# One kernel for cross-attention and an iterated feed-forward: a root for each of the first four batches, and the last group's output projection moved ahead of seven gate chunks

**Profiler page.** One profiled execution on the slowest core, in us unless ns is written; L12 is line 12 of the kernel. 1 busy time (PEld: TensorE's weight loads), 2 busy tenths in 40 slices (PEclk: granted clock), 3 DMA queues, 4 the chain that ended last, 5 costly groups with the idle time before them and its releaser, 6 DMA issues.

```text
span 422.6 us, 7962 instructions
## 1 busy us (share of the span) xinstructions
PE 372.2 (88%) x3026; PEld 286.0 (68%) x3026; DVE 265.8 (63%) x503; ACT 170.5 (40%) x364; POOL 132.5 (31%) x128
## 2 busy tenths in 40 slices
PE   1979999999999999999999998799889999985451
PEld 0668768689779789779789877799844554453230
DVE  1574999715998254999153999922764254227996
ACT  1254545532444331454431355440122212219893
POOL 1101445410443020435020343710251430226875
PEclk9979999999999999999999999899989999995555
DMA  7964004000001000002000002008790000100333
GB/s 224 319 155 98 0 2 172 1 2 2 0 18 54 2 2 0 0 0 70 0 0 0 2 2 101 0 2 327 279 396 3 2 0 2 41 0 19 98 86 109
DMA packets 6562, 27.36 MB, mean 65 GB/s; under 512 B 1158, under 2 KB 1286, under 8 KB 5246
## 3 DMA queue, kind: packets, MB, share of 16 engines
q1 hardware_dynamic: 6526, 26.90, 19.0%
HBM read 23.58 MB, written 3.28 MB: 64 GB/s over the span
## 4 chain that ended last, share of the span: by engine, by line
PE 64%; DVE 24%; issue 6%; ACT 4%; DMA 1%; POOL 0%; DVEq 0%; ACTq 0%; POOLq 0%
PE ps_mm L456 37%; PE ps_mm L800 5%; PE ps_heads L852 3%; PE ps_heads L828 3%; PE ps_heads L588 3%; DVE probs_t L1391 3%; DVE probs_t L1381 3%; DVE kv_arena L1383 2%; PE ps_pv L602 2%; DVE normed L1285 2%; DVE kv_arena L1724 2%; PE ps_heads L574 2%; ACT c_arena L1226 2%; DVE normed L1436 1%; PE ps_pv L814 1%
## 5 line engine op out<-in xcount | busy, mean ns | idle before, releaser
L1784 POOL TENSOR_TENSOR kv_arena<-kv_arena,probs_t 100x720 f32<-100x720 f32 x32 | 45.2, 1413 | 90.0 <-DVE probs_t L1396 88.9
L1010 ACT ACTIVATE kv_arena<-kv_arena 100x720 f32<-100x720 f32 x32 | 25.7, 802 | 64.3 <-DVE kv_arena L1383 64.3
L456 PE MATMUL ps_mm<-c_arena,wkv_arena 128*128 128x360 f32 x128 | 42.2, 471 | 0.0
L1752 POOL TENSOR_TENSOR ctx_l<-c_arena,ctx_h 128x360 fp32r<-128x360 f32 x16 | 14.2, 893 | 76.1 <-ACT ctx_h L988 76.1
L456 PEld LDWEIGHTS ps_mm<-c_arena,wkv_arena 128*128 128x128 f32 x128 | 23.2, 190 | 11.5 <-issue 0.9
L951 ACT ACTIVATE t_arena<-ps_mm,half_gate_b 128x400 f32<-128x400 f32 x16 | 9.5, 593 | 52.9 <-PE ps_mm L456 30.3
L1381 DVE TENSOR_REDUCE probs_t<-ps_heads 100x8 f32<-100x720 f32 x32 | 28.9, 902 | 2.9 <-PE ps_heads L574 2.7
L1019 ACT ACTIVATE kv_arena<-ps_heads 90x800 f32<-90x800 f32 x32 | 26.6, 832 | 9.2 <-PE ps_heads L588 9.1
L588 PE MATMUL ps_heads<-ident,kv_arena 100*90 100x100 f32 x256 | 28.0, 253 | 2.1 <-DVE kv_arena L1383 2.1
L1383 DVE TENSOR_TENSOR kv_arena<-ps_heads,probs_t 100x720 f32<-100x720 f32 x32 | 29.0, 908 | 1.1
L588 PEld LDWEIGHTS ps_heads<-ident,kv_arena 100*90 100x90 f32 x256 | 24.4, 126 | 7.9 <-issue 4.5
(11 more groups left out here) (192 smaller groups left out, 912.7 us busy)
## 6 DMA issues: line engine op xcount, KB each, us to landing
w_arena<-in_d SPq DMA_DIRECT2D x1, 4096.0 KB, 13.4
kv_arena<-in_d SPq DMA_DIRECT2D x1, 4096.0 KB, 14.8
out<-kv_arena SPq DMA_DIRECT2D x16, 200.0 KB
c_arena<-in_ctx_tail SPq DMA_DIRECT2D x4, 720.0 KB, 6.1
x<-in_x SPq DMA_DIRECT2D x1, 2400.0 KB
wkv_arena<-in_wk SPq DMA_DIRECT2D x1, 1024.0 KB, 5.0
a_arena<-in_wq SPq DMA_DIRECT2D x1, 1024.0 KB, 10.3
stage<-in_wv SPq DMA_DIRECT2D x1, 1024.0 KB, 9.6
```

The costliest lines, as they stand in the source:

```text
L456: mm = pe.matmul(bank[0:rows, 0:cols], lhs, rhs, start=(n == 0), stop=(n == len(mats) - 1))
L1010: act.activation(w, w, ACT.Exp, scale=SCALE).then_inc(raised, 1)
L1752: pool.tensor_tensor(ctx_l[c % 2][:, :, 0:rows], raw, ctx_h[c % 2][:, :, 0:rows].bitcast(F32), ALU.subtract).then_inc(ctx_low_made, 1)
L1784: pool.tensor_tensor(w, w, inv, ALU.mult).then_inc(divided, 1)
```

**Starting point.**

| | before |
|---|---|
| time, median of 3 | 420.86 us |
| profiled execution: its time, its span | 424.39 us, 422.6 us |
| TensorE busy (share of the span) | 372.2 us (88%) |
| VectorE, ScalarE, GpSimd busy | 265.8, 170.5, 132.5 us |
| mean granted TensorE clock | 0.934 of full speed |
| TensorE on the chain that ended last | 64% |
| statistics of one batch at L1414 (a round of two VectorE instructions) | 1.0 us |
| a root of four batches on GpSimd | 1.0 us |
| normalisations L1436, median and longest of 16 | 0.538 us, 3.835 us |
| TensorE waits between 256 and 272 us | 1.44 us (L588), 2.18 us (L627) |

**Task.**

```python
h = layernorm(x); h = rmsnorm(h, norm_w)
q, k, v = h @ wq.T, ctx @ wk.T, ctx @ wv.T              # 16 heads of 32
out = softmax(mask(q k^T * scale)) v @ wo.T
x = x + sigmoid(h @ wg.T) * out
y = layernorm(x)
thought = layer_norm(y)[:, -1, :] @ agg_w + agg_b        # the last row of each batch
for _ in range(4):
    t = gelu(layer_norm(thought) @ d1_w + d1_b)
    thought = thought + (t @ d2_w + d2_b)
gate = sigmoid(y @ gate_w + gate_b)
x = x + layer_norm(y + gate * (thought @ bc_w + bc_b)[:, None, :])
```

**Patch.**

1. The first group's variances and roots are made batch by batch instead of once for four; the warming matmuls go from 8 to 6; key chunks, turns and weight splits at the start are put in another order.
2. In the last group on TensorE, three whole gate chunks and two thirds of a fourth of group 0 move from before the output projection to behind it, and gate chunk (1,2) is cut into three pieces around the thought's first product.
3. `normalise2` is a `scalar_tensor_tensor` whose root is a tensor operand, in place of a `tensor_scalar` with two scalars.
4. The statistics of the last group move behind the thought's first product and into the steps; its root is taken one step later. SyncE's program is unchanged.

```diff
-HEAT = 8
+HEAT = 6
...
 # TensorE, start
-                for m in range(3):
-                    project_k(tail, 0, m)
+                project_k(tail, 0, 0)
+                project_k(tail, 0, 1)
                 turn_x(0, 0, open_bank[0])
                 turn_x(0, 1, open_bank[1])
-                project_k(tail, 0, 3)
+                project_k(tail, 0, 2)
                 turn_x(0, 2, open_bank[2])
                 turn_x(0, 3, open_bank[3])
+                project_k(tail, 0, 3)
...
 # TensorE, last group
+                        project_g(g, 0)
+                        turn_half(g, 2, 0)
                         project_g(g, 1)
                         turn_half(g, 2, 1)
+                        turn_x2(0, 0)
                         project_g(g, 2)
                         mix_batch(g, 2)
+                        turn_x2(0, 1)
+                        project_g(g, 3, 0, 5)
+                        turn_x2(0, 2)
+                        project_g(g, 3, 5, 8)
+                        turn_half(g, 3, 0)
+                        turn_x2(0, 3)
+                        turn_half(g, 3, 1)
                         project_g(g, 3, 8)
+                        mix_batch(g, 3)
+                        turn_x2(1, 0)
+                        gate(0, 0)
+                        pe.wait_ge(mix_kept, GB * g + GB)
+                        for m in range(KD):
+                            project_o(g, m)
+                            if m < GB - 1:
+                                turn_x2(1, m + 1)
+                        gate(0, 1, 0, 4)
+                        for b, bank in enumerate((ps_pv, ps_pt[:, 0, :], ps_pt[:, 1, :], ps_s[:, 0, :])):
+                            turn_back(g, b, bank)
+                        gate(0, 1, 4)
+                        gate(0, 2)
+                        gate(0, 3)
-                        turn_half(g, 3, 0)
-                        gate(0, 0)
-                        turn_x2(1, 0)
-                        gate(0, 1)
-                        turn_half(g, 3, 1)
-                        turn_x2(1, 1)
-                        gate(0, 2)
-                        mix_batch(g, 3)
-                        turn_x2(1, 2)
-                        gate(0, 3)
-                        turn_x2(1, 3)
-                        pe.wait_ge(mix_kept, GB * g + GB)
-                        for m in range(KD):
-                            project_o(g, m)
-                        for b, bank in enumerate((ps_tr, ps_pt[:, 0, :], ps_pt[:, 1, :], ps_s[:, 0, :])):
-                            turn_back(g, b, bank)
...
 # TensorE, around the thought's first product
-            for m in range(KD - 1):
-                gate(1, m)
+            gate(1, 0)
+            gate(1, 1)
             turn_thought(0)
+            gate(1, 2, 0, 4)
...
+            gate(1, 2, 4, 9)
             add_parts(0)
-            gate(1, KD - 1)
+            gate(1, 2, 9)
+            gate(1, 3)
...
 # VectorE
+            def measure_first(b):
+                statistics(0, b)
+                dve.wait_ge(mv_made, b + 1)
+                dve.tensor_scalar(vr[:, b:b + 1], mv[:, b, 1:2], 1.0 + EPS_IN, EPS_LN * EPS_IN, ALU.mult,
+                                  ALU.add).then_inc(first_var_ready, 1)
...
-                dve.tensor_scalar(normed[:, b % 2, :], x[:, bass.ds(i, 1), :].rearrange("p a n -> p (a n)"),
-                                  mean1[:, bass.ds(i, 1)], rstd1[:, bass.ds(i, 1)],
-                                  ALU.subtract, ALU.mult).then_inc(norm2_ready, 1)
+                dve.scalar_tensor_tensor(out=normed[:, b % 2, :], in0=x[:, bass.ds(i, 1), :].rearrange("p a n -> p (a n)"),
+                                         scalar=mean1[:, bass.ds(i, 1)], in1=rstd1[:, bass.ds(i, 1)].to_broadcast([L, D]),
+                                         op0=ALU.subtract, op1=ALU.mult).then_inc(norm2_ready, 1)
...
-            for b in range(GB - 1):
-                statistics1(NG - 1, b)
             dve.wait_ge(last_row_loaded, 16)
...
-            statistics1(NG - 1, GB - 1)
+            statistics1(NG - 1, 0)
...
+                if s == 0:
+                    statistics1(NG - 1, 1)
+                if s == 1:
+                    statistics1(NG - 1, 2)
+                    statistics1(NG - 1, 3)
...
 # GpSimd
-                rstd_of(0)
+                for b in range(GB):
+                    pool.wait_ge(first_var_ready, b + 1)
+                    pool.tensor_tensor(rstd[:, b:b + 1], vr[:, b:b + 1], minus_half[:, 0:1], ALU.pow
+                                       ).then_inc(first_rstd_ready, 1)
...
-                if i == 1:
+                if i == 2:
                     rstd1_of(NG - 1)
```

More of the change, by code:

```diff
@@ L242, in xattn_ffn @@
         ctx_high_made, ctx_low_made = sem("ctx_high_made"), sem("ctx_low_made")
+        first_var_ready, first_rstd_ready = sem("first_var_ready"), sem("first_rstd_ready")
         st_made, mv_made, var_ready, rstd_ready, norm_ready = (
@@ L629, in turn_x2, with gate @@
                 t.then_inc(tr2_done, 1)
-            def gate(s, m):
+            def gate(s, m, first=0, last=None):
                 project("fg", KD * s + m + 1, P, GL, in_parts(fg_h, fg_l, *x2_parts(s), m),
-                        [(low_made["fg"], KD), (tr2_used, GB * s + GB)])
+                        [(low_made["fg"], KD), (tr2_used, GB * s + GB)], first, last)
             def tail_part():
@@ L690, in body @@
                         mix_batch(g, 2)
+                    elif not last:
+                        project_g(g, 0)
+                        turn_half(g, 2, 0)
+                        project_g(g, 1)
+                        turn_half(g, 2, 1)
+                        project_g(g, 2)
+                        mix_batch(g, 2)
+                        project_g(g, 3)
                     else:
@@ L693, in body @@
                         turn_half(g, 2, 0)
-                        if last:
-                            pe.wait_ge(x1_ready, GB * g)
-                            turn_x2(0, 0)
                         project_g(g, 1)
                         turn_half(g, 2, 1)
-                        if last:
-                            turn_x2(0, 1)
+                        turn_x2(0, 0)
                         project_g(g, 2)
                         mix_batch(g, 2)
[L703 to L707, removed]
-                        project_g(g, 3, 8)
+                        turn_x2(0, 1)
[5 more added lines that the diff above has]
+                        turn_half(g, 3, 1)
+                        project_g(g, 3, 8)
+                        mix_batch(g, 3)
[12 more added lines that the diff above has]
+                        gate(0, 3)
                     n = g + 1
@@ L725, in body @@
                             project_q(n, m)
-                    else:
-                        turn_half(g, 3, 0)
-                        gate(0, 0)
-                        turn_x2(1, 0)
-                        gate(0, 1)
-                        turn_half(g, 3, 1)
-                        turn_x2(1, 1)
-                        gate(0, 2)
-                        mix_batch(g, 3)
-                        turn_x2(1, 2)
-                        gate(0, 3)
-                        turn_x2(1, 3)
-                        pe.wait_ge(mix_kept, GB * g + GB)
-                        for m in range(KD):
-                            project_o(g, m)
-                        for b, bank in enumerate((ps_tr, ps_pt[:, 0, :], ps_pt[:, 1, :], ps_s[:, 0, :])):
-                            turn_back(g, b, bank)
                 pe.wait_ge(picks_made, 1)
@@ L1028, in tail_part @@
                 keep_k(tail, 0, 1, ps_mm[1])
-                keep_k(tail, 0, 2, ps_mm[0])
                 keep_x_high(0, 0, open_bank[0])
                 keep_x_high(0, 1, open_bank[1])
-                for k in range(KD):
-                    split_high("wq", k)
-                keep_k(tail, 0, 3, ps_mm[1])
+                split_high("wq", 0)
+                split_high("wq", 1)
+                keep_k(tail, 0, 2, ps_mm[0])
                 keep_x_high(0, 2, open_bank[2])
                 keep_x_high(0, 3, open_bank[3])
+                split_high("wq", 2)
+                split_high("wq", 3)
+                keep_k(tail, 0, 3, ps_mm[1])
                 for k in range(KD):
@@ L1086, in body @@
                             split_high("wo", k)
+                    elif not last:
+                        keep_g(g, 0)
+                        keep_half(g, 2, 0)
+                        raise_half(g, 3, 1)
+                        keep_g(g, 1)
+                        keep_half(g, 2, 1)
+                        keep_g(g, 2)
+                        keep_batch(g, 2)
+                        keep_g(g, 3)
                     else:
@@ L1089, in body @@
                         keep_half(g, 2, 0)
[L1090 to L1093, removed]
                         raise_half(g, 3, 1)
+                        split_high("fg", 0, tail.v_tiles * NG)
                         keep_g(g, 1)
```

(94 more changed lines are left out.)

**Estimate beforehand.** TensorE was taken to bound both changed stretches, so its waits and lower-clock time count. Start -4.8, last group +5.5 and statistics +2.2 sum to +2.9 us, given as 423.5 us; range 417 to 427.5.

**Outcome.** The edit cost 2.6% of the run time.

The change made the kernel slower: 432.18 us, the median of 4 runs (430.87 to 432.64), against 421.31 us before (with a fourth run beside the three of the 420.86 us); the ratio is 1.0255, with a 95% interval of 1.022 to 1.029. The profiled execution after took 430.87 us with a span of 429.1 us, 6.5 us more than the span of before. That is less than the 10.9 us between the medians: the profiled execution of before (424.39 us) lay above all of its other runs, the one of after at the low end of its own.

What follows compares the result with a forecast made beforehand.

Steps and rivals of the forecast that it cites:

- start: roots by batch, fewer warming matmuls, new order: At the query projection: wait cut from 2.8 to 1 us, start 2.1 us earlier, higher clock; 4.8 us gained.
- last group: chunks moved, rows behind d1: Last group on TensorE: two waits and a clock dip go (some 4 us), but late rows lose about 5.5 us.
- statistics in the steps: Ahead of the third step's measure: two batches (2.0 us), a root (1.0 us) and a normalisation; 2.2 us more.
- The clock's part of the term: Query projection at the start: its first 18 matmuls take about 2.7 us less at the higher clock.
- The last rows behind d1: Row load queues behind d1: rows land near 306.5 instead of 302.4 us; TensorE idles some 12 us, restarts at lower clock.
- The way to the other side: Last group: row load doesn't queue behind d1, seven gate chunks hide its latency, 10 us gained; about 409 us.

Runs made afterwards that it cites:

- both repairs: The kernel after with the last group's statistics and root back where they were, and bias rows, last rows and agg loaded ahead of d1: 415.92 us, ratio 0.9872.

**Why the prediction was right and wrong.**

The main cause of the slowdown is the last group's statistics, moved into the steps of the thought, with their root one step later. Put alone into the kernel before, they cost 8.6 us (ratio 1.0208, 1.0168 to 1.0248); taken alone out of the kernel after, they give back 7.5 us. The second cause, nearly as large, is the load of the last rows, which the new order of gate chunks puts behind the 4 MB load of d1: with the rows loaded ahead of it the kernel took 7.6 us less. Most of the second was in the prediction, most of the first was not. The start of the change gives 4.1 us back.

| term | predicted | measured |
|---|---|---|
| start: roots by batch, fewer warming matmuls, new order | -4.8 us | -4.1 us, run alone |
| last group: chunks moved, rows behind d1 | +5.5 us | +6.8 us (below) |
| statistics in the steps | +2.2 us | +8.6 us, run alone |
| sum | +2.9 us, given as 423.5 us | +10.9 us, 432.18 us |

The last group's +6.8 us is the kernel after with the statistics back, 2.7 us over before, less the start's -4.1 us; it is uncertain by more than 1 us, as each of the two runs is. The measured terms add up to 11.3 us, as they come from separate runs. The forecast's own sum, 420.86 us and 2.9, is 423.8 and not 423.5, which changes nothing.

**The direction was right, the time was not:** slower was given a chance of 0.33 and within 1% one of 0.50, and 432.18 us lies above the range of 417 to 427.5 us.

**The start.** Predicted were a wait of 1 us for the query projection, the full clock, and its start 2.1 us sooner. In the profile TensorE waited 0.7 us, the granted clock was 1.00 where it had been 0.50, and the projection began 2.8 us sooner. With the start alone the kernel took 417.87 us (ratio 0.99). The clock's part of the term, some 2.7 us, is less sure than that looks: the kernel with the late statistics alone has the old start, waited 2.7 us there, and its profiled execution still ran the projection at 1.00. So the old start does not have the half clock in every execution, and that the term came near may be in part luck.

**The last rows behind d1.** The prediction had d1 issued near 292.5 us on the clock of before; less the 4.8 us from the start this is 287.7, and it was 288.3. The rows took 12.3 us instead of 2.9, TensorE waited 12.3 us (12 predicted), and the thought was turned at 304.85 us against 304.7 by the prediction's own sum. With the rows and agg loaded ahead of d1, the kernel took 424.6 us instead of 432.2. This term was low by only 1.3 us, about the uncertainty of its measure.

**The failed step: statistics in the steps, "2.2 us more".** This term was mis-sized: put alone into the kernel before, the late statistics cost 8.6 us. (In a step the thought is turned, then multiplied by d1, the first product, and by d2, the second.) The term counted VectorE's part: two batches (2.0 us), a root and a normalisation ahead of the third step's measure. That part held: the variance of the thought stood 32.0 us behind the first step's turn, against 29.2 before, 2.8 us later, and some 0.5 us of that was slack, so 2.3 us. It left out two things.

- *What else stands in GpSimd's program.* The group's root waits 14.4 us for the statistics, and four raises of gates (1 is added to each of four gate chunks) wait behind it, though all four had their inputs by 338 us at the latest (in the run with the raises ahead, the last of them ran at 337.7 us). They then ran for 4.8 us between the group's root and the root of the thought, which started 2.3 us after its input was there. With the raises ahead of the group's root this gap was gone, and from the first step's turn to the third's it was 33.3 us instead of 36.0 (31.5 in the kernel before). The Trainium skill states the order behind this in "PSUM — Partial Sum Buffer", section "Engine vs sequencer instructions": GpSimd's queue is strictly first in, first out; the trace agrees, with 14.4 us of idle time in front of work that was ready.
- *The clock after a wait.* TensorE's wait of 4.9 us was followed by a granted clock of about 0.57 for 4 us, at or near its lower level of 1.2 GHz, and the product with d1 took 4.63 us instead of 3.64. It took 5.17 us with the raises moved (behind a wait of 2.2 us), 5.86 us with the rows loaded ahead of d1 (4.9 us) and 6.18 us with the late statistics alone (5.1 us). So the price is 1.0 to 2.5 us, and the length of the wait doesn't set it: the same 4.9 us had 1.0 us behind it in one kernel and 2.2 us in another. The Trainium skill, in "TensorE: Matmul & The Clock Gate", "Part 1: The HAM clock gate", puts it that "the default state is throttled, and activity releases the throttle", and these four products agree. The prediction counted such a clock behind the 12 us wait, and none behind this one.

These two and the VectorE part explain the profiles: from the first step's turn, the third's came 4.5 us later than in the kernel before (5.1 us with the late statistics alone), the product was 1.0 to 2.5 us slower, and the second product started 6.0 us later (8.1 us). The timed 8.6 us is at the upper end; the rest, half a microsecond, lies within the interval of the run.

**The way to the other side**, rows not queued behind d1 and 409 us: the queue was there. With the rows put ahead and the statistics back the kernel took 415.92 us, not 409. A part of the difference is that d1 and d2 themselves were then awaited (in the profile of both repairs 1.0 us for d1 and 3.3 us for d2, whose product then took 5.34 us instead of 3.64); the rest was not separated.

The last group's new order bought next to nothing even so: with both repairs it took 415.92 us, against 417.87 us for the start alone, and the two ratios' intervals (0.9825 to 0.992 and 0.9874 to 0.9926) overlap. What the new form of the normalisation is worth by itself was not run.

**What to carry to other kernels.**

When work is moved on one engine, read the whole program of every engine that its result passes through: the delay is not only the moved work, but everything that an in-order engine holds behind the wait, here 4.8 us of ready work that ran at the worst time. Making data ready sooner (x was whole 16 us sooner) is worth nothing while its small load is issued behind a large one; move the issue too, and then look at which large load is awaited next. A wait on TensorE is priced with the products behind it at the lower clock, as a range: one profiled execution shows one price. For the same reason a stretch at the lower clock in a profile of one execution is not yet a loss that every execution has.

**What the runs showed of the hardware that had not been expected.**

- The clock behind a pause of TensorE differs between executions. At the start of the kernel before, a pause of 2.8 us was followed by a granted clock of 0.50 for some 6 us; with the same start and only the statistics late, a pause of 2.7 us was followed by 1.00 throughout. In the steps, pauses of 2.2 to 5.1 us made the same product take 4.63, 5.17, 5.86 and 6.18 us in four kernels, against 3.64.
- The mean granted clock goes with the time of a run: of 25 runs of the kernel before, the five with 0.934 took 423.3 to 423.8 us and the six with 0.948 took 420.6 to 421.6 us. The profiled execution had 0.934.
- The normalisation with its root as a tensor takes 0.74 us undisturbed against 0.54 us for the form with two scalars. Beside GpSimd both forms were held up: up to 3.83 us in the old form, 1.91 us at most in the new one, in different surroundings, so the forms aren't compared by it. The Trainium skill ("SBUF — State Buffer", section "SBUF: two separate sides") names a port pair that VectorE and GpSimd take in turns, also for a VectorE instruction with two SBUF inputs; the new form has two, and the 1.21 to 1.91 us beside GpSimd agree.
